# Queries left unnormalised, scores multiplied by the inverse norms, constants in four transfers, a new order of calls

## The chip, the cores and the metric

The kernel runs on the 8 cores of one Trainium2 chip. Each core takes one of 8 sequences of 256 tokens with 128 features through the whole network, and the cores don't talk to each other. The time is that of the slowest core, in microseconds (us) of the device. A core has the engines TensorE (PE), VectorE (DVE), ScalarE (ACT), GpSimd (POOL) and the queue of SyncE (SP), which issues the transfers. Each engine takes its instructions strictly in the order in which they were written, and waits on semaphores for the others.

## The reference, cut to what matters

```python
x = x + linear_attention(layernorm(x))        # once
for block in (F1, F2):                         # B lies between them
    y = layernorm(x)
    for i in range(6):                         # six layers in each
        y = attn_layer(shift(y), ...) + y
        y = ffn_layer(shift(y), ...) + y
    x = x + y
    if block is F1:
        x = x + B(layernorm(x))                # rms norm, gated sliding window attention

def attn_layer(x, Wqkv, qs, ksc, Wo):          # 16 heads of 64
    q, k, v = split(x @ Wqkv)
    q = q / max(norm(q), 1e-12) * qs
    k = k / max(norm(k), 1e-12) * ksc
    q = q * cos * scale + rotate_half(q) * sin * scale
    k = k * cos / scale + rotate_half(k) * sin / scale
    # windows of 32 queries, each sees its own and the previous 32 keys
    sim = mask(8 * q @ k.T); attn = softmax(sim)
    return (attn @ v) @ Wo
def ffn_layer(x, ...):
    a, gate = split(layernorm(x) @ W1 + b1)
    return a * gelu(gate) @ W2 + b2
```

The norm of a query is one number for each token and head. It can be divided out of the query before the product with the keys, or out of the row of scores after it.

## The kernel before

A unit of work is one tile of 128 tokens in one attention layer with the feed-forward layer behind it: 13 attention layers (6 of F1, B, 6 of F2) by 2 tiles make 26 units, 24 of them with a feed-forward part ("FFN units"). The units run in steps, software-pipelined: in a step PE projects the queries, keys and values of one unit and forms its scores, while the unit before it gets its values (the product with the softmax weights), the output projection and the feed-forward part. The feed-forward result of a unit is the input of the same tile in the next layer, which is projected at the start of the next step. So two steps in a row hold one full layer of a tile. The second tile of a layer also reads the last window of the first: its values have 16 more matmuls (L515) and its weights two more copies (L734). Steps whose values belong to a second tile are called odd here, the others even.

Names and lines, one FFN unit from start to end. Calls j = 0 and 1 handle the keys (two halves of eight heads), j = 2 and 3 the queries; b = 0 and 1 are the same two halves for scores and weights.

- PE `project_qk` L428 fills the banks pj. ACT `take_squares` L694 squares them into sq. DVE `turn` L986 multiplies by the rotary tables into turned. DVE `sum_squares` L942 sums the squares by head.
- DVE `qk_root` (g = 0 keys, g = 1 queries): nine small dependent instructions (L958 to L972, then helpers at L835 and L847) that give the inverse norms rn. Their scratch is the bank tp0 for the keys and the bank sc0 for the queries.
- POOL `turn_add` L1237 adds the two halves of turned into rot; POOL `turn_norm` L1246 multiplies rot by rn, for keys and queries.
- PE `transpose_qk` L454 transposes rot into the banks tp. ACT `drain_qk` copies them to kT (L717, two instructions a call) or qT (L713).
- PE `scores_mask` L465 and `scores` L480 make the scores in sc0 and sc1. DVE `scores_max` L995 and `scores_less_max` L1002 take the maximum off. ACT `exps` L725 writes the weights pr. DVE `weight_sums` L1009 and `invert_sums` L1023 give 1/sum; POOL `normalise` L1211 multiplies; DVE `transpose_weights` L1031 writes prT.
- POOL `place_own` L1224 and ACT `place_before` (L734, L737) copy prT into dense and cross. PE `values` L510 and L515; ACT `outputs` L745; PE `out_proj` L533 (with `add_to_y` L379); ACT `set_mid` L756.
- The layer norm of the middle: PE `mid_centre` L366, ACT `mid_squares` L666, PE `mid_var` (L372, L374), DVE `mid_root` (six small instructions that give rstd) and `mid_keep` L875, PE `mid_spread` L384, DVE `ffn_scale` L1045 and `ffn_offset` L1052.
- PE `ffn_hidden` L547 (two calls), ACT `gelu` L774, DVE `ffn_gated` L1059, PE `ffn_out` (L379, L559), ACT `set_next` L767, which writes the next input x_in.

ACT loads a function table before its first Gelu and again before the next Exp (ACT_TABLE_LOAD at L774 and L725). `project_v` L441 fills a pj bank with values, and `take_v` L702 moves them to v. `between_stacks` is what is done only between F1, B and F2. `keep_busy(n)` L362 is n matmuls on zeros.

What sets the order is the list of calls in each engine's `for step in STEPS:` loop, written by hand, one list an engine; an engine never passes a waiting instruction. The transfers are all issued from SP, in the order of L346, L347 and the loop behind them, long ahead of their use but for the first ones: `early` (the input, the norm constants, identity) and `late` (all other constants). PE's and DVE's `linear_attention` and POOL's tables wait for `late`.

## Time and profile before

| | |
|---|---|
| runs | 623.11, 622.98, 621.20 us; median 622.98 |
| profiled execution, own time | 624.64 us |
| its span on the slowest core (core 5) | 622.8 us |
| spans of the 8 cores | 618.1 to 622.8 us |
| busy on that core | PE 536.3 us (86%), DVE 477.6 (77%), ACT 433.8 (70%), POOL 368.8 (59%) |
| chain that ended last | PE 45%, ACT 15%, POOL 14%, DVE 14%, issue 9%, DMA 2% |
| POOL's multiply by the inverse norms, L1246 | 96 instructions, 99.1 us, 1042 ns each |
| DVE's subtraction of the maximum, L1002 | 52 instructions, 36.4 us, 699 ns each |

Busy time of an engine is the sum of its instructions; the chain of waits is followed back from the last instruction through whatever released each one. The profile belongs to one execution, whose own time is 1.84 us longer than the span of its slowest core.

### The profile page before, as it was taken

How to read it: one execution, taken by the hardware profiler on the slowest of the kernel's cores; microseconds unless marked ns; L12 is line 12 of the kernel's file. 1: busy time of each engine (PE TensorE's matmuls, PEld its weight loads, DVE VectorE, ACT ScalarE, POOL GpSimd, SP SyncE). 2: the span in 40 equal slices, each digit the busy share in tenths (PEclk: the TensorE clock that was granted, in tenths of full speed). 3: DMA queues.
4: the chain of work that ended last, by engine and by line, in shares of the span. 5: the costliest groups of instructions: out<-in, count | busy, mean ns of one | idle time of the engine just before them, and what ended most of it. 6: DMA issues, size and time to landing. Idle time of an engine off the chain costs nothing.

```text
span 622.8 us, 14390 instructions; the slowest of 8 cores (618.1 to 622.8 us)
## 1 busy us (share of the span) xinstructions
PE 536.3 (86%) x5083; PEld 354.7 (57%) x5083; DVE 477.6 (77%) x1262; ACT 433.8 (70%) x850; POOL 368.8 (59%) x471
## 2 busy tenths in 40 slices
PE   6877898899889988988977888998898899889955
PEld 3424575566556655754744645755565567557554
DVE  2468889888888888896245798888889888888842
ACT  1135877977787788776755659778877877797762
POOL 6256577558656955773131765595578558655930
PEclk8878999999999999999999999999999999999968
DMA  8600123022032220210301320230321212100000
GB/s 242 221 2 19 51 69 103 2 99 74 2 104 68 68 67 39 70 68 2 105 10 58 106 68 2 69 104 1 104 70 37 75 63 69 36 2 3 1 7 4
DMA packets 6119, 36.78 MB, mean 59 GB/s; under 512 B 672, under 2 KB 928, under 8 KB 2592
## 3 DMA queue, kind: packets, MB, share of 16 engines
q1 hardware_dynamic: 6048, 35.86, 17.6%
q8 instruction: 41, 0.67, 0.5%
q14 instruction: 30, 0.25, 0.1%
HBM read 35.73 MB, written 0.13 MB: 58 GB/s over the span
## 4 chain that ended last, share of the span: by engine, by line
PE 45%; ACT 15%; POOL 14%; DVE 14%; issue 9%; DMA 2%; POOLq 0%; ACTq 0%; DVEq 0%; SPq 0%
PE tp L454 7%; PE pj L441 6%; POOL dense L1224 6%; PE sc L480 5%; ACT L725 5%; PE pj L428 5%; PE mm L533 4%; ACT pr L725 4%; POOL rot L1237 4%; PE mm L547 3%; DVE sums L1009 3%; DVE turned L986 3%; PE pv L510 3%; POOL rot L1246 3%; DVE prT L1031 2%
## 5 line engine op out<-in xcount | busy, mean ns | idle before, releaser
L1211 POOL TENSOR_TENSOR pr<-pr,rs 128x512 f32<-128x512 f32 x52 | 54.0, 1042 | 190.2 <-DVE rs L1023 190.2
L428 PE MATMUL pj<-attn_w,x_in 128*128 128x512 f32 x192 | 108.6, 654 | 48.0 <-DVE turned L986 25.9
L1237 POOL TENSOR_TENSOR rot<-turned 128x512 f32<-128x512 f32 x96 | 121.1, 1271 | 18.9 <-DVE turned L986 15.9
L986 DVE TENSOR_TENSOR turned<-pj,tabs 128x1024 f32<-128x1024 f32 x96 | 116.3, 1211 | 4.8 <-ACT sq L694 3.0
L1246 POOL TENSOR_TENSOR rot<-rot,rn 128x512 f32<-128x512 f32 x96 | 99.1, 1042 | 10.7 <-DVE rn L847 7.0
L1224 POOL COPY dense<-prT 32x256 f32<-32x256 f32 x208 | 81.8, 393 | 9.6
L428 PEld LDWEIGHTS pj<-attn_w,x_in 128*128 128x128 f32 x192 | 29.5, 192 | 96.6 <-DVE turned L986 51.6
L694 ACT ACTIVATE sq<-pj 128x512 f32<-128x512 f32 x96 | 57.4, 598 | 24.9 <-PE pj L428 23.7
L737 ACT ACTIVATE dense<-prT 32x256 f32<-32x256 f32 x156 | 64.6, 414 | 7.2 <-DVE prT L1031 5.3
L454 PE MATMUL tp<-early_sb,rot 128*128 128x128 f32 x416 | 62.8, 278 | 6.5 <-POOL rot L1246 6.4
L717 ACT ACTIVATE kT<-tp 64x512 f32<-64x512 f32 x104 | 61.2, 589 | 7.4 <-PE tp L454 6.2
L942 DVE TENSOR_REDUCE ssq<-sq 128x8 f32<-128x512 f32 x96 | 64.1, 667 | 0.2 <-ACT sq L694 0.2
L480 PE MATMUL sc<-kT,qT 128*32 128x128 f32 (+1 forms) x1664 | 56.2, 269 | 3.1 <-ACT qT L713 2.1
L454 PEld LDWEIGHTS tp<-early_sb,rot 128*128 128x128 f32 x416 | 46.7, 141 | 20.5 <-POOL rot L1246 18.9
L995 DVE TENSOR_REDUCE mx<-sc 128x8 f32<-128x512 f32 x52 | 35.9, 691 | 26.9 <-PE sc L480 26.9
L533 PE MATMUL mm<-oT,attn_w 128*128 128x128 f32 x416 | 53.3, 281 | 0.0
L480 PEld LDWEIGHTS sc<-kT,qT 128*32 128x32 f32 x1664 | 42.2, 109 | 15.6 <-ACT qT L713 15.3
L533 PEld LDWEIGHTS mm<-oT,attn_w 128*128 128x128 f32 x416 | 48.4, 191 | 4.4 <-issue 4.3
L441 PE MATMUL pj<-attn_w,x_in 128*128 128x512 f32 x96 | 50.0, 603 | 0.0
L756 ACT ACTIVATE x_mid<-mm 64x128 f32<-64x128 f32 x48 | 13.1, 273 | 42.0 <-PE mm L533 41.4
L510 PEld LDWEIGHTS pv<-dense,v 128*64 128x64 f32 x416 | 24.1, 142 | 31.4 <-issue 31.4
L1009 DVE TENSOR_REDUCE sums<-pr 128x8 f32<-128x512 f32 x52 | 35.1, 675 | 7.4 <-ACT pr L725 7.4
(158 smaller groups left out, 970.5 us busy)
## 6 DMA issues: line engine op xcount, KB each, us to landing
attn_w<-attn_w SPq DMA_DIRECT2D x26, 1024.0 KB, 5.2
ffn_w<-ffn_w SPq DMA_DIRECT2D x12, 533.0 KB, 3.4
late_sb<-late SPq DMA_DIRECT2D x1, 1547.5 KB, 10.6
early_sb<-early SPq DMA_DIRECT2D x1, 321.0 KB, 3.2
out<-out_sb SPq DMA_DIRECT2D x2, 64.0 KB, 1.6
```

The costliest lines, as they stand in the source:

```text
L428: pe.matmul(pj[j % 2][:, :], x, w_qk(layer)[:, j * 512:(j + 1) * 512], start=True, stop=True).then_inc(pj_filled, 1)
L441: pe.matmul(pj[j % 2][:, :], x, w_v(layer)[:, j * 512:(j + 1) * 512], start=True, stop=True).then_inc(pj_filled, 1)
L454: last = pe.transpose(tp[j % 2][:, i * 128:(i + 1) * 128], rot[:, c:c + 128], ident)
L480: last = pe.matmul(out[w * WIN:(w + 1) * WIN, :, CTX - (k1 - k0):], qT[:, c, w * WIN:(w + 1) * WIN], kT[:, c, :, k0:k1], start=False, stop ...
L533: last = pe.matmul(mm_y, w_o(layer)[:, c, :], oT[:, c, :], start=(c == 0 and not is_ffn(m)), stop=(c == HP - 1), skip_group_check=True)
L717: last = act.activation(kT[r, c:c + 4, e, t * 128:(t + 1) * 128], src[r], ACT.Copy)
L737: last = act.activation(dense[up, hs, r], prT[r, hs, 0:WIN], ACT.Copy)
L942: dve.tensor_reduce(ssq[:, j * 8:(j + 1) * 8], by_head(sq[:, j * 512:(j + 1) * 512]), AX_X, ALU.add).then_inc(summed, 1)
L986: dve.tensor_tensor(turned[:, j, :, :].rearrange("p k (h c) -> p k h c", c=DH), by_head(pj[j % 2][:, :]).unsqueeze(1).to_broadcast([128, 2 ...
L1224: last = pool.tensor_copy(dense[r, hs, r], prT[r, hs, WIN:CTX])
L1237: pool.tensor_tensor(dst, by_cos, by_sin[:, :, ::-1, :], ALU.add).then_inc(added, 1)
L1246: pool.tensor_tensor(q, q, rn[:, j * HALF:(j + 1) * HALF].unsqueeze(2).to_broadcast([128, HALF, DH]), ALU.mult).then_inc(rot_done, 1)
```

## The change

1. The inverse norms of the queries are no longer applied by POOL. `turn_norm` is called for the keys alone, and PE transposes the queries as soon as `turn_add` is done. A new DVE call, `scores_scale`, multiplies a half of the scores (PSUM, 128 x 512) by the inverse norms of the queries once the maximum is off, and `exps` waits for it. This is so in the 24 FFN units; B has no such norm. The semaphore rot_done becomes k_done.
2. `early` is cut in two transfers (193 KB with the input and the norm constants, then 128 KB with the two identities), `late` in two (416 KB with the weights and constants of the linear attention, then 1131.5 KB with mask, rotary tables and the rest). PE's wait for the second part of `early` stands ahead of the spreads of the first norm; POOL's tables and DVE's mask copy wait for the second part of `late`. DVE's two casts (identb, maskb) go behind its `linear_attention`.
3. Dummy matmuls are added: 10 ahead of the first transposes, 20 and 4 ahead of the two values calls of the last unit, 5 behind its `mid_var`.
4. The lists of calls are reordered on PE, ACT, DVE and POOL.

The core of the diff:

```diff
-EARLY, EARLY_COLS = layout([("x", T), ("centre", D), ("mean", 1), ("ident", 128), ("spread", 128), ("eps", 1)])
+EARLY, EARLY_COLS = layout([("x", T), ("centre", D), ("mean", 1), ("eps", 1), ("ident", 128), ("spread", 128)])
+EARLY_PART, LATE_PART = EARLY["ident"][0], LATE["mask"][0]
...
-            sp.dma_start(early[:, :], early_dram).then_inc(early_in, 16)
-            sp.dma_start(late[:, :], late_dram).then_inc(late_in, 16)
+            sp.dma_start(early[:, 0:EARLY_PART], early_dram[:, 0:EARLY_PART]).then_inc(early_in, 16)
+            sp.dma_start(early[:, EARLY_PART:], early_dram[:, EARLY_PART:]).then_inc(ident_in, 16)
+            sp.dma_start(late[:, 0:LATE_PART], late_dram[:, 0:LATE_PART]).then_inc(late_in, 16)
+            sp.dma_start(late[:, LATE_PART:], late_dram[:, LATE_PART:]).then_inc(rest_in, 16)
...
             def transpose_qk(n, j):
                 if is_ffn(n):
-                    pe.wait_ge(rot_done, 4 * ffn_unit(n) + j + 1)
+                    if n == 0 and j == 0:
+                        keep_busy(10)
+                    if j < 2:
+                        pe.wait_ge(k_done, 2 * ffn_unit(n) + j + 1)
+                    else:
+                        pe.wait_ge(added, 4 * ffn_unit(n) + j + 1)
...
             def values(m, b):
+                if m == UNITS - 1:
+                    keep_busy((20, 4)[b])
...
             def mid_var(m):
                 norm_var(("ffn", m))
+                if m == UNITS - 1:
+                    keep_busy(5)
...
             def exps(n, b):
-                act.wait_ge(sc_less, 2 * n + b + 1)
+                if is_ffn(n):
+                    act.wait_ge(sc_scaled, 2 * ffn_unit(n) + b + 1)
+                else:
+                    act.wait_ge(sc_less, 2 * n + b + 1)
...
+            def scores_scale(n, b):
+
+                r, x = ffn_unit(n), by_head(sc[b][:, :])
+                dve.wait_ge(sc_less, 2 * n + b + 1)
+                dve.wait_ge(rn_steps[1], QK_STEPS * (r + 1))
+                dve.tensor_tensor(x, x, rn[:, H + b * HALF:H + (b + 1) * HALF].unsqueeze(2).to_broadcast([128, HALF, CTX]),
+                                  ALU.mult).then_inc(sc_scaled, 1)
...
             dve.wait_ge(late_in, 16)
+            linear_attention()
+            dve.wait_ge(ident_in, 16)
             dve.tensor_copy(identb[:, :], ident).then_inc(halved, 1)
+            dve.wait_ge(rest_in, 16)
             dve.tensor_copy(maskb[:, :, :], mask.rearrange("p (t c) -> p t c", t=TILES)).then_inc(halved, 1)
-            linear_attention()
...
             def turn_norm(n, j):
-                pool.wait_ge(rn_steps[j // 2], QK_STEPS * (r + 1))
+                pool.wait_ge(rn_steps[0], QK_STEPS * (r + 1))
...
              for step in STEPS:
+                turn_add(step - 1, 0)
+                turn_add(step - 1, 1)
                 turn_norm(step - 1, 0)
                 turn_norm(step - 1, 1)
                 turn_add(step - 1, 2)
-                turn_norm(step - 1, 2)
                 turn_add(step - 1, 3)
-                turn_norm(step - 1, 3)
```

Three places of the new order matter most.

PE, from the first transposes of a unit to its first scores (an even step of F1; tp0, tp1 banks of transposes, pj0 and pj1 values, pv the variance and then its spread, sc0 and sc1 masks and scores). Before:

```order
L454 MATMUL tp0<-early_sb,rot 128x128 x4
L454 MATMUL tp1<-early_sb,rot 128x128 x4
L366 MATMUL mm<-x_mid,early_sb 128x128
L441 MATMUL pj0<-attn_w1,x_in 128x512
L372 MATMUL pv<-early_sb 128x1
L374 MATMUL pv<-early_sb,csq 128x1
L465 MATMUL sc0<-maskb,identb 128x512
L465 MATMUL sc1<-maskb,identb 128x512
L454 MATMUL tp0<-early_sb,rot 128x128 x4
L441 MATMUL pj1<-attn_w1,x_in 128x512
L384 MATMUL pv<-early_sb,rstd 128x128
L480 MATMUL sc0<-kT,qT 32x128 x16
```

And after:

```order
L463 MATMUL tp0<-early_sb,rot 128x128 x4
L445 MATMUL pj0<-attn_w1,x_in 128x512
L370 MATMUL mm<-x_mid,early_sb 128x128
L463 MATMUL tp1<-early_sb,rot 128x128 x4
L376 MATMUL pv<-early_sb 128x1
L378 MATMUL pv<-early_sb,csq 128x1
L463 MATMUL tp0<-early_sb,rot 128x128 x4
L474 MATMUL sc1<-maskb,identb 128x512
L463 MATMUL tp1<-early_sb,rot 128x128 x4
L474 MATMUL sc0<-maskb,identb 128x512
L388 MATMUL pv<-early_sb,rstd 128x128
L489 MATMUL sc0<-kT,qT 32x128 x16
```

The second values call (pj1) has left this stretch, the last transposes (second tp1 row) have come into it, and the centring of the middle norm now stands behind a values call.

PE, directly behind it, from the hidden matmuls (mm the gate half, pv the other) to the end of the feed-forward part. Before:

```order
L547 MATMUL mm<-xn,ffn_w1 128x128 x2
L547 MATMUL mm<-xn,ffn_w1 85x128
L454 MATMUL tp1<-early_sb,rot 128x128 x4
L547 MATMUL pv<-xn,ffn_w1 128x128 x2
L547 MATMUL pv<-xn,ffn_w1 85x128
L480 MATMUL sc1<-kT,qT 32x128 x16
L379 MATMUL mm<-x_mid,early_sb 64x128 x2
L559 MATMUL mm<-hid,ffn_w1 128x128 x3
```

And after:

```order
L558 MATMUL mm<-xn,ffn_w1 128x128 x2
L558 MATMUL mm<-xn,ffn_w1 85x128
L558 MATMUL pv<-xn,ffn_w1 128x128 x2
L558 MATMUL pv<-xn,ffn_w1 85x128
L489 MATMUL sc1<-kT,qT 32x128 x16
L445 MATMUL pj1<-attn_w1,x_in 128x512
L383 MATMUL mm<-x_mid,early_sb 64x128 x2
L570 MATMUL mm<-hid,ffn_w1 128x128 x3
```

Here the transposes have gone, and the second values call stands ahead of the output of the feed-forward part (L559, now L570).

ACT, from the squares of the middle norm to the next input (kT and qT drains of the transposes, gate the Gelu, pr the exponentials, v the values, x_in the next input). Before:

```order
L666 ACTIVATE csq<-mm 128x128
L717 ACTIVATE kT<-tp 64x4x128 x4
L713 ACTIVATE qT<-tp 128x512
L702 ACTIVATE v<-pj 128x512
L774 ACT_TABLE_LOAD
L774 ACTIVATE gate<-mm,late_sb 128x128
L713 ACTIVATE qT<-tp 128x512
L774 ACTIVATE gate<-mm,late_sb 128x128
L774 ACTIVATE gate<-mm,late_sb 85x128
L725 ACT_TABLE_LOAD
L725 ACTIVATE pr<-sc 128x512
L767 ACTIVATE x_in<-mm,late_sb 64x128 x2
```

And after:

```order
L731 ACTIVATE kT<-tp 64x4x128 x2
L680 ACTIVATE csq<-mm 128x128
L731 ACTIVATE kT<-tp 64x4x128 x2
L727 ACTIVATE qT<-tp 128x512 x2
L791 ACT_TABLE_LOAD
L791 ACTIVATE gate<-mm,late_sb 128x128 x2
L791 ACTIVATE gate<-mm,late_sb 85x128
L742 ACT_TABLE_LOAD
L742 ACTIVATE pr<-sc 128x512
L716 ACTIVATE v<-pj 128x512 x2
L784 ACTIVATE x_in<-mm,late_sb 64x128 x2
```

The squares csq have gone behind the first drain of the keys, both query drains stand ahead of the Gelu, and both copies of the values stand between the first exponential and x_in. On ACT the squares of the second projection also go ahead of the first `place_before`. On DVE `turn` 1 goes ahead of the first sum of squares, the third sum of squares leaves the middle of the keys' root, `turn` 3 goes ahead of the queries' root, and the six steps of `mid_root` are laced with steps 4 to 8 of the queries' root; between F1, B and F2 the first `weight_sums` goes ahead of the sums and norms of `between_stacks`, and the `invert_sums` calls among them.

## Rows read from the trace of the kernel before

**Rows 1.** Busy time by engine in an odd and an even step, cut at first scores.
```profile
196.21:217.77 21.56, 19.46 (x209) 13.55 (x209) 18.50 (x49) 17.28 (x35) 14.47 (x19) 1.00 0.16 50
217.77:238.95 21.18, 18.86 (x177) 12.33 (x177) 18.39 (x48) 16.55 (x33) 14.17 (x19) 1.00 0.24 77
```
**Rows 2.** The chain that ended last, pieces in order of time: start, us, what.
```profile
210.55 0.44 PE sc L515 x16
...
211.35 1.98 PE mm L533 x16
...
216.13 0.51 PE tp L454 x4
216.65 0.86 PE pj L441 x2
217.50 0.22 PE pv L384 x2
...
218.85 0.86 PE mm L547 x6
```
**Rows 3.** ACT in order of time: start, us, engine, line, op, operands, [idle before].
```profile
213.37 0.57 ACT L756 ACTIVATE x_mid<-mm 64x128 f32<-64x128 f32 x2 [1.74 <-PE mm L533]
214.52 0.28 ACT L666 ACTIVATE csq<-mm 128x128 f32<-128x128 f32 x1 [0.58 <-PE mm L366]
214.69 2.40 ACT L717 ACTIVATE kT<-tp 64x512 f32<-64x512 f32 x4
...
223.18 0.75 ACT L767 ACTIVATE x_in<-mm,late_sb 64x128 f32<-64x128 f32 x2
```
**Rows 4.** PE in order of time, the even step.
```profile
228.49 1.09 PE L510 MATMUL pv<-dense,v 128*64 128x128 f32 x16
...
234.78 0.66 PE L454 MATMUL tp<-early_sb,rot 128*128 128x128 f32 x4 [0.24 <-POOL rot L1246]
```
**Rows 5.** POOL in order of time, the even step.
```profile
226.70 3.45 POOL L1224 COPY dense<-prT 32x256 f32<-32x256 f32 x8
230.23 2.50 POOL L1237 TENSOR_TENSOR rot<-turned 128x512 f32<-128x512 f32 x2
232.69 2.04 POOL L1246 TENSOR_TENSOR rot<-rot,rn 128x512 f32<-128x512 f32 x2
```
**Rows 6.** DVE in order of time, from the same two steps.
```profile
209.50 0.18 DVE L968 TENSOR_TENSOR tp<-tp,rn 128x16 f32<-128x16 f32 x1
209.59 0.67 DVE L942 TENSOR_REDUCE ssq<-sq 128x8 f32<-128x512 f32 x1
...
219.63 0.70 DVE L1002 TENSOR_TENSOR sc<-sc,mx 128x512 f32<-128x512 f32 x1
220.85 0.90 DVE L1059 SCALAR_TENSOR_TENSOR hid<-pv,late_sb,gate 128x128 f32<-128x128 f32 x3 [0.52 <-PE pv L547]
```
**Rows 7.** The start, the chain that ended last.
```profile
1.17 10.61 DMA late_sb<-late
```
**Rows 8.** The start, engines in order of time.
```profile
8.58 0.42 DVE L1094 TENSOR_TENSOR a_in<-both_cen,pv 128x256 f32<-128x256 f32 x1 [0.91 <-PE pv L582]
...
11.83 1.12 PE L390 MATMUL pj<-a_in,late_sb 128*64 128x256 f32 x2 [2.95 <-DMA late_sb<-late]
...
14.63 3.32 PE L362 MATMUL tp<-idle_in 128*128 128x512 bf16 x8
```
**Rows 9.** The start, by stretch: columns as rows 1, then granted clock, DMA share, GB/s.
```profile
4.00:8.00 4.00, 3.35 (x20) 2.21 (x19) 1.70 (x9) 0.38 (x1) 2.45 (x3) 1.00 0.87 217
12.00:16.00 4.00, 4.00 (x12) 2.02 (x13) 1.31 (x4) 0.45 (x2) 4.00 (x7) 0.50 0.96 326
```
**Rows 10.** PE in order of time: the first unit, and the last.
```profile
48.89 1.08 PE L480 MATMUL sc<-kT,qT 128*32 128x64 f32 x32 [0.69 <-ACT qT L713]
...
602.46 1.98 PE L510 MATMUL pv<-dense,v 128*64 128x128 f32 x16 [6.36 <-POOL dense L1224]
...
615.00 1.62 PE L547 MATMUL mm<-xn,ffn_w 128*128 128x128 f32 x6 [0.93 <-DVE xn L1052]
```

More of the change, by code:

```diff
@@ L632, in _ @@
             for step in STEPS:
+                between_stacks(step - 3, 0)
+                between_stacks(step - 3, 1)
                 between_stacks(step - 3, 2)
@@ L635, in _ @@
                 project_qk(step - 1, 1)
+                between_stacks(step - 3, 3)
                 project_qk(step - 1, 2)
@@ L638, in _ @@
                 project_qk(step - 1, 3)
-                between_stacks(step - 3, 3)
                 values(step - 2, 1)
@@ L654, in _ @@
                 ffn_hidden(step - 2, 1)
[L655 removed]
                 ffn_hidden(step - 2, 0)
                 scores(step - 1, 1)
+                project_v(step - 1, 1)
                 ffn_out(step - 2)
[L659 to L660 removed]
         @block.scalar
@@ L814, in _ @@
                 exps(step - 1, 0)
+                take_v(step - 1, 0)
+                take_v(step - 1, 1)
                 set_next(step - 2)
@@ L961, in qk_root @@
                 if i == 1:
-                    wait(dve, rot_done, 4 * (r - 1) + 2 * g + 2)
+                    if g == 0:
+                        wait(dve, k_done, 2 * r)
+                    else:
+                        wait(dve, sc_scaled, 2 * r)
                     guess(x, y).then_inc(steps, 1)
@@ L1146, in _ @@
                 qk_root(step, 0, 2)
+                between_stacks(step - 2, 5)
                 qk_root(step, 0, 3)
-                sum_squares(step, 2)
                 qk_root(step, 0, 4)
@@ L1153, in _ @@
                 qk_root(step, 0, 8)
+                sum_squares(step, 2)
+                turn(step, 2)
                 sum_squares(step, 3)
-                turn(step, 2)
+                turn(step, 3)
                 qk_root(step, 1, 0)
@@ L1179, in _ @@
                 scores_less_max(step, 0)
+                scores_scale(step, 0)
                 ffn_gated(step - 1, 0)
                 ffn_gated(step - 1, 1)
+                scores_max(step, 1)
                 ffn_gated(step - 1, 2)
-                scores_max(step, 1)
                 scores_less_max(step, 1)
+                scores_scale(step, 1)
+                weight_sums(step, 0)
                 between_stacks(step - 1, 0)
                 between_stacks(step - 1, 2)
+                invert_sums(step, 0)
                 between_stacks(step - 1, 1)
-                weight_sums(step, 0)
                 between_stacks(step - 1, 3)
+                weight_sums(step, 1)
+                invert_sums(step, 1)
+                transpose_weights(step, 0)
         @block.gpsimd
@@ L1269, in _ @@
                 place_own(step - 1, 1)
-                turn_add(step, 0)
-                turn_add(step, 1)
 def constants():
```

65 lines of the change are left out of this document (28 added, 37 removed).

## The prediction

> **What bounds the kernel now.** I read the busy time by stretch first, cut where a unit's first scores start, since all that follows in a step hangs on them. The odd step took 21.56 us, the even 21.18, and no engine is free: PE 19.5 and 18.9, DVE 18.5 and 18.4, ACT 17.3 and 16.6, with POOL at 14.5 and 14.2 [rows 1]. So this is no kernel in which one engine sets the pace, and work taken from POOL buys nothing by being taken from POOL. The reader is to see that DVE, which gets the work, has about 3 us a step left, in pieces. Next I read the chain of waits. In an odd step it runs through PE from the output projection (211.35) through transposes and values call to the spread at 217.50 and the scores at 217.77 [rows 2]. Last came each engine in order of time. In the even step it is POOL: weights normalised, copies place_own 226.70 to 230.15, two sums, two key norms to 234.73, and only then PE's second transposes, which had waited [rows 4, 5]. On ACT the next input x_in is written from 223.18 to 223.93 [rows 3]. In ACT's list it stands between the two exponentials, so the second, and with it sums, weights and place_own, comes after it.
>
> **The change part by part.** I lay the new lists over the even step, s being the start of its first scores (217.77).
>
> *Query norms.* POOL loses two instructions of 1.02 us each (two in 2.04 [rows 5]). They stood behind the key norms, not in the chain above, so I count nothing for them except where PE waits: it may now transpose queries at once. DVE gains two instructions a unit. The nearest row is the subtraction, same shape and bank, 0.70 us [rows 6]; the bounds are 0.63 (its start-to-start spacing where nothing depends on it, as 219.63 against the next free work, an estimate from its 0.70 less the 0.07 by which neighbours overlap) and 1.04, POOL's time for the same size. I take 0.7, so 24 x 2 x 0.7 = 33.6 us of DVE work. The first, at s+2.6 to s+3.3, falls into the 0.52 us for which DVE waits for the hidden matmuls [rows 6] and is early for the first exponential, which waits for ACT's table until s+4.2. The second ends at s+6.3, and ACT isn't ready for the second exponential before the next input is written, before at s+6.2. So the scales are covered, by ACT; if that cover goes they cost up to 0.7 a step.
>
> *The lacing of the two roots.* Independent small DVE work overlaps: the third sum of squares starts 0.09 us after the start of a 0.18 us step of the root [rows 6], a dependent step 0.21 after. Laced, the six middle steps (some 1.25 us) run under queries' steps 4 to 8 (5 x 0.21); together they need 1.3 instead of 2.3 us: -1.0 a step. With this DVE takes +1.4 - 1.0 - 0.5 (filled idle) = about the same per step. It stays just under the step's length.
>
> *The second values call ahead of the output, the transposes out of the way.* PE: +0.86 - 0.43 (the transposes are the 0.51 less the wait at its start) [rows 2] up to L559. ACT: two copies of 0.5 (one of the four drains that take 2.40 is 0.60; two in a row start some 0.5 to 0.6 apart) come in ahead of x_in, but the Gelu calls start without a drain between them. Both ways x_in comes at s+6.6 to s+6.8 instead of s+6.16; I take +0.5. Queued behind it on ACT are the second exponential, the squares and place_before, and these pass it on: place_own, values and output projection all come 0.5 later.
>
> *From the output projection to the next scores.* In the odd step before, the projection ended at 213.33, s+17.1 [rows 2]; in the even one without the 32 short matmuls L515 (0.44 each call [rows 2]) at s+16.2. Even step after: s+16.8 with the 0.5 and rounding. PE then has transposes 0.43, values call 0.86, centring 0.22, transposes 0.43: s+18.75. ACT: x_mid 0.57, first key drain 1.2 (half of 2.40), squares 0.28, second key drain 1.2 [rows 3]: s+20.05. Then the last transposes, which need that drain, 0.43, a mask 0.23 and the spread 0.22 [rows 2]: scores at s+21.0, 0.1 to 0.2 earlier than before, since POOL's norms (now to s+17.5) and PE overlap. POOL's sums of the queries end at s+20.0, just in time. Odd step: no slack of POOL is there to absorb the 0.5, the projection ends at s+17.6, the second transposes at 19.55, the drain at 20.8, scores at s+21.8 to s+22.0 against 21.56: +0.35. The squares there come 0.28 + 1.2 later than they would ahead of the drain, and the root on DVE waits for them, and behind it steps 4 to 8 of the queries' root, and behind those the mask of sc0, whose bank is their scratch. A pair of steps gives +0.2; 12 pairs: +2.4 us. This is a small difference of large terms: each step may be off by 0.3 either way, from which I keep -7 and +14 as ends (24 x 0.3 and 24 x 0.6).
>
> *The start.* late landed 10.61 us after its issue, and PE stood 2.95 us before the linear attention [rows 7, 8]. Its clock was then 0.50 [rows 9], the lower level, so that eight dummy matmuls took 3.32 us and hid everything behind them until 17.9 [rows 8]. Now 321 + 416 = 737 KB have to be in; at the 217 GB/s of the stretch 4 to 8 [rows 9] that is 2 us behind the 4 us at which early came, so 6 to 7. The linear attention then waits for its input instead, which ends at 9.00 [rows 8]: start at 9.05, 2.8 earlier, at full clock; its three projections take 1.4 instead of 3.0, and the scores wait for DVE and ACT (2.3 us behind the projections, as before) until 12.9 instead of 17.9. Gain 5.0 to 5.3, I take 5.1; bounds 2.8 (clock low all the same) and 5.4. The second part of late lands when all of late did, 11.8, and POOL's tables (8.3 us) end long before they are needed. The two casts move into a wait of DVE behind the linear attention: nothing.
>
> *The first unit.* PE waited for POOL, then ran its transposes slowly. With ten dummies, no query norms and both query transposes ahead of the scores, the second scores no longer wait 0.69 for a drain [rows 10]. Scores come 2 us sooner, 1.4 go to the two scales: -1.0, bounds -2 and 0.
>
> *The end.* The last values call ran at 1.98 us per 16 matmuls after PE had stood 6.36 us [rows 10], against 1.09 at full clock [rows 4]. Warm, the two calls take 1.5 each instead of 2.6, but the second waits for place_own and four dummies (0.9): -1.5. Hidden matmuls 1.62 and as much again, against 0.86 [rows 2, 10]: -1.0. Sum -2.5; bounds -3.5 and, where the twenty dummies run slow (20 x 0.415 = 8.3 against the wait of 6.4), +2.
>
> *Between F1, B and F2*, four steps: weight_sums off the norm's path (0.6), no wait of the second scores for a drain (0.69), against values call and copies in front of the centring. I take -0.35 each, -1.4 in all, bounds -4 and +1.5.
>
> **Sum.** -5.1 - 1.0 - 2.5 - 1.4 + 2.4 = -7.6 us on 624.64, the profiled execution's own time (622.8 span and 1.84 around it): 617.0. The median of the runs is 1.66 under that execution, so 615.4.
>
> **The rivals.**
> *ACT's order costs more (slower).* Place: squares behind a drain, x_in behind two copies, in every FFN unit. Before, ACT reached the squares without anything ahead of them and still waited 0.58 for PE [rows 3]; for it speaks that ACT has only 4 us a step free, against it that the even step has slack on POOL. If even steps lose it too, 0.6 a step: 24 x 0.6 = +14.4 in place of +2.4, so 627.4. It decides from (5.1+1.0+2.5+1.4)/24 = 0.42 us a step on.
> *The same at 0.35 to 0.42 a step* gives back just what start and end bring: 621.5 to 623, no change.
> *The steps shorten.* PE no longer waits for POOL's query norms and DVE's root is laced; should place_own be the only chain left and x_in be as early as before, each step loses 0.3: -7.2 in place of +2.4, 605.8. For it: the waits of PE on POOL [rows 4]. Against: the 0.43 us added in front of L559.
> *The constants come no earlier.* All goes through one queue, and smaller transfers could be slower: without the 5.1, 620.5. Against: 2 us of margin. The Trainium skill (DMA: Bandwidth & Descriptors, Bandwidth) has a rule that speaks for it, to batch transfers to 1 MiB or more for three quarters of peak. By that rule, with half the rate of the rows for the 416 KB, they would land near 9 and still cost nothing; no run so far shows the small transfer.
> *The lacing brings nothing.* Then DVE ends the root 1.0 later, which after its slack costs 0.6 in an even and 1.0 in an odd step, 12 x 1.6 = +19: 634.6. The row on the sum of squares (0.09 after a 0.18 us step, [rows 6]) speaks against it. The Trainium skill (VectorE: DVE Perf Modes, The DRAIN you can't avoid) says that the next operation does not start until the pipe is empty, and excepts operations that are not held; by its first half this rival would hold, and the row decides for the exception.
>
> **How the numbers follow.** What can be told from no change here is about 0.3%, 1.9 us. Forecast 0.48 (its own range 611 to 620), constants no earlier 0.06, shorter steps 0.15: faster, 0.69 together. No change 0.12. ACT's order 0.17 and no lacing 0.02: slower 0.19. The range holds 8 in 10: 607 leaves out half of the shorter steps, 627 half of ACT's rival and the last one.
>
> **What would show it.** In the profile after: the linear attention starting at 9, with a granted clock near 1.00 from 12 to 16; L1032 at 0.7 us, 48 times, with the first exponential not waiting for it; x_in ending 6.6 to 6.8 behind the first scores; even steps of 21.0 and odd ones of 21.9; values of the last unit at 1.1 per 16 matmuls. It is wrong if odd and even steps together are longer than 43.6 or shorter than 42.3, if DVE waits for the middle variance by more than 1 us in even steps too, or if the dummies of the last unit delay its values.

## The result and the profile after

| | before | after |
|---|---|---|
| runs | 5, median 621.66 (621.20 to 623.11) | 5, median 624.80 (624.56 to 625.12) |
| ratio, 95% interval | | 1.0044 (1.0029 to 1.0059) |
| spans of the 8 cores | 618.1 to 622.8 | 621.0 to 622.9 |
| odd step, even step (core 0) | 21.56, 21.19 | 22.30, 21.25 |

The changed kernel is slower by 0.44%, 3.1 us. 615.4, by gains of 7.6, was forecast, and 624.8 lies inside the range of 607 to 627. Some executions are in a slower state, in which the cores of one die or both show a lower granted clock; all medians in this document are of the other executions. The engines do what the diff says: POOL's busy time on core 5 falls from 368.8 to 317.5 us, DVE's rises from 477.6 to 489.4.

The page after, the chain by engine (share of the span), then one group (busy, mean ns, idle before and its releaser):

```profile
PE 65%; DVE 15%; ACT 10%; issue 7%; POOL 1%; DVEq 0%; POOLq 0%; ACTq 0%
...
L432 PE MATMUL pj<-attn_w,x_in 128*128 128x512 f32 x192 | 103.5, 642 | 52.6 <-DVE turned L1006 32.4
```

And the same group before:

```profile
L428 PE MATMUL pj<-attn_w,x_in 128*128 128x512 f32 x192 | 108.6, 654 | 48.0 <-DVE turned L986 25.9
```

POOL has left the chain (14% before, 1% now), and PE's share is up from 45 to 65%. The group is PE's projections. The third projection of a unit goes into the bank of the first, so it waits until DVE's `turn` has read that bank. The projections stood 52.6 us in all, 32.4 of them for `turn`; before it was 48.0 and 25.9.

After, by stretch, as [rows 1]: an odd step, an even one, and the end from the last unit's first scores. The separate line is the same end before. All are core 5:

```profile
191.68:213.99 22.31, 19.68 (x210) 13.70 (x209) 18.95 (x50) 17.44 (x35) 12.20 (x16) 1.00 0.15 49
213.99:235.24 21.25, 18.79 (x177) 12.54 (x176) 18.95 (x50) 16.59 (x33) 12.20 (x16) 1.00 0.24 76
593.75:622.90 29.15, 21.97 (x232) 15.10 (x231) 12.48 (x33) 14.72 (x31) 5.19 (x10) 0.98 0.02 6
```
```profile
590.72:622.80 32.08, 18.99 (x205) 16.50 (x204) 11.51 (x31) 15.09 (x31) 5.84 (x11) 0.77 0.02 5
```

PE is busy nearly as long as before in a step (19.68 against 19.46, 18.79 against 18.86), and the clock is at 1.00 in both: of the 0.75 us that the odd step got longer, 0.53 is waiting. The end gained 2.9 us and shows the clock back at 0.98 from 0.77.

The chain through the odd step after (start, us, what):

```profile
197.65 0.37 issue
198.01 0.37 ACT x_in L784
198.40 0.61 ACT pr L742
199.03 0.70 DVE sums L1038
...
200.50 1.20 DVE turned L1006
...
201.74 1.12 PE pj L432 x2
...
203.10 1.09 PE pv L521 x16
...
207.52 2.00 PE mm L544 x16
...
212.86 0.63 PE tp L463 x4
213.49 0.35 PE sc L474
213.83 0.22 PE pv L388 x2
```

Two things are to be seen. After x_in the chain goes through ACT's second exponential, its sum, a weight transpose and `turn` to the third projection. The odd step before had this chain too, but earlier: x_in ended at s+6.16 and the third projection started at s+9.53, now at s+6.70 and s+10.06. Then the weighting by values starts 0.24 late. The rows of PE and ACT there say why:

```profile
203.10 1.09 PE L521 MATMUL pv<-dense,v 128*64 128x128 f32 x16 [0.24 <-ACT dense L754]
```
```profile
196.34 1.08 ACT L716 ACTIVATE v<-pj 128x512 f32<-128x512 f32 x2
197.62 0.76 ACT L784 ACTIVATE x_in<-mm,late_sb 64x128 f32<-64x128 f32 x2 [0.20 <-PE mm L570]
...
200.53 0.60 ACT L708 ACTIVATE sq<-pj 128x512 f32<-128x512 f32 x1 [0.26 <-PE pj L432]
...
201.58 1.27 ACT L754 ACTIVATE dense<-prT 32x256 f32<-32x256 f32 x3
```

ACT's second square stands ahead of the placing, which ends at 202.85. In the even step ACT has no `cross` copies to make and the wait is absent. The values call starts at s+11.42 in the odd step (203.10 less 191.68), where before it was s+10.72 (206.93 less 196.21).

Where the time went, on core 0, whose clock was at 1.00 in the linear attention of both profiles. The last two columns take the run e1 below (start and end changed, old order) as the base:

| us | before | after | e1 | after less e1 |
|---|---|---|---|---|
| to the second unit's scores | 63.56 | 60.83 | 61.27 | -0.44 |
| ten steady steps of F1 | 213.88 | 217.71 | 213.67 | +4.04 |
| four steps between F1, B and F2 | 95.26 | 97.18 | 95.25 | +1.93 |
| ten steady steps of F2 | 213.75 | 217.74 | 213.72 | +4.02 |
| end | 32.05 | 29.14 | 30.89 | -1.75 |
| span | 618.5 | 622.6 | 614.8 | +7.8 |

The steady steps are the same on all eight cores (213.7 to 214.1 before, 217.6 to 217.9 after) and at a clock of 1.00. The other rows are not: the clock fell in them on some cores and not on others, which is taken up under e1, e5 and e12.

### The profile page after: what moved, and what is told of

The parts are those of the page before. It is cut to its first block, busy times and chain, and to the rows that moved or that the text cites. A ratio compares the mean times of both kernels' runs of the same rounds, so it can differ in the third digit from the quotient of the medians.

```text
span 622.9 us, 14473 instructions; the slowest of 8 cores (621.0 to 622.9 us)
## 1 busy us (share of the span) xinstructions
PE 538.9 (87%) x5122; PEld 357.1 (57%) x5122; DVE 489.4 (79%) x1310; ACT 435.9 (70%) x850; POOL 317.5 (51%) x423
## 4 chain that ended last, share of the span: by engine, by line
PE 65%; DVE 15%; ACT 10%; issue 7%; POOL 1%; DVEq 0%; POOLq 0%; ACTq 0%
PE pj L432 9%; PE mm L544 8%; PE sc L489 8%; DVE turned L1006 5%; PE tp L463 5%; PE pv L521 5%; PE sc L521 4%; PE pj L445 4%; ACT kT L731 4%; PE mm L570 3%; PE mm L558 3%; PE mm L383 3%; DVE sums L1038 3%; PE pv L558 2%; PE sc L474 2%
## 5 line engine op out<-in xcount | busy, mean ns | idle before, releaser
L432 PE MATMUL pj<-attn_w,x_in 128*128 128x512 f32 x192 | 103.5, 642 | 52.6 <-DVE turned L1006 32.4
L432 PEld LDWEIGHTS pj<-attn_w,x_in 128*128 128x128 f32 x192 | 31.4, 193 | 94.6 <-DVE turned L1006 53.1
L463 PE MATMUL tp<-early_sb,rot 128*128 128x128 f32 x416 | 64.2, 276 | 4.4 <-POOL rot L1279 1.0
L959 DVE TENSOR_REDUCE ssq<-sq 128x8 f32<-128x512 f32 x96 | 62.6, 672 | 0.0
L445 PE MATMUL pj<-attn_w,x_in 128*128 128x512 f32 x96 | 51.6, 620 | 0.0
L1279 POOL TENSOR_TENSOR rot<-rot,rn 128x512 f32<-128x512 f32 x48 | 49.1, 1043 | 1.7 <-DVE rn L864 1.7
L1038 DVE TENSOR_REDUCE sums<-pr 128x8 f32<-128x512 f32 x52 | 35.3, 679 | 10.6 <-ACT pr L742 10.6
## 6 DMA issues: line engine op xcount, KB each, us to landing
late_sb<-late SPq DMA_DIRECT2D x1, 1131.5 KB, 10.1
```

The lines of the kernel that those rows point to most:

```text
L432: pe.matmul(pj[j % 2][:, :], x, w_qk(layer)[:, j * 512:(j + 1) * 512], start=True, stop=True).then_inc(pj_filled, 1)
L445: pe.matmul(pj[j % 2][:, :], x, w_v(layer)[:, j * 512:(j + 1) * 512], start=True, stop=True).then_inc(pj_filled, 1)
L463: last = pe.transpose(tp[j % 2][:, i * 128:(i + 1) * 128], rot[:, c:c + 128], ident)
L959: dve.tensor_reduce(ssq[:, j * 8:(j + 1) * 8], by_head(sq[:, j * 512:(j + 1) * 512]), AX_X, ALU.add).then_inc(summed, 1)
```

## The experiments

Each time is a median of two (e4, e7, e8) to nine executions, with its ratio to the kernel before on the same chip. Step lengths are read between first scores on core 0; steady steps agree with core 5 within 0.02.

| us | median | ratio (interval) | first scores, first step | odd, even | four between | end |
|---|---|---|---|---|---|---|
| before | 621.6 | 1 | 43.18, 20.38 | 21.56, 21.19 | 95.26 | 32.05 |
| after | 624.80 | 1.0044 | 38.93, 21.90 | 22.30, 21.25 | 97.18 | 29.1 |
| e1 | 617.64 | 0.9934 (0.9913-0.9955) | 40.88, 20.39 | 21.55, 21.18 | 95.25 | 30.9 |
| e2 | 641.10 | 1.0312 (1.0289-1.0336) | 43.70, 23.30 | 22.14, 21.83 | 95.66 | 32.1 |
| e3 | 625.27 | 1.0058 (1.0035-1.0081) | 39.87, 22.41 | 22.76, 20.91 | 94.04 | 29.3 |
| e4 | 637.47 | 1.0254 (1.0223-1.0284) | 40.89, 22.14 | 22.81, 21.78 | 96.85 | 29.6 |
| e5 | 619.63 | 0.9957 (0.9942-0.9971) | 40.91, 18.80 | 22.29, 21.26 | 93.58 | 29.1 |
| e6 | 621.37 | 0.9998 (0.9983-1.0013) | 42.90, 20.39 | 21.55, 21.18 | 94.84 | 32.3 |
| e7 | 634.80 | 1.0209 (1.0180-1.0239) | 39.86, 22.31 | 22.71, 21.67 | 97.06 | 29.1 |
| e8 | 629.53 | 1.0125 (1.0095-1.0154) | 39.25, 21.76 | 22.21, 21.72 | 97.00 | 29.2 |
| e9 | 623.87 | 1.0034 (1.0017-1.0051) | 39.84, 21.90 | 22.12, 21.25 | 96.21 | 29.1 |
| e10 | 619.70 | 0.9969 (0.9959-0.9979) | 39.46, 22.20 | 22.12, 20.99 | 93.99 | 29.2 |
| e11 | 614.97 | 0.9892 (0.9875-0.9909) | 40.88, 20.38 | 21.55, 21.18 | 94.31 | 28.6 |
| e12 | 620.85 | 0.9988 (0.9978-0.9998) | 40.65, 22.76 | 21.55, 21.18 | 95.25 | 32.2 |

The first step, the four between and the end depend on where the clock fell, so here are all eight cores of the profiled execution (the granted clock of the stretch in brackets):

| us | first step | four between | end |
|---|---|---|---|
| before | 20.4 on two cores (1.00), 21.2 to 21.4 on six (0.92) | 95.2 to 95.3 | 31.8 to 32.3 |
| after | 21.8 to 21.9 on eight (0.92) | 95.0 on one, 95.3 to 95.6 on four, 97.1 to 97.2 on three | 29.1 to 29.2 |
| e1 | 20.4 on five (1.00), 21.2 to 21.4 on three (0.92) | 95.2 to 95.3 | 29.3 to 29.4 on three, 30.9 on five |
| e5 | 18.8 on eight (1.00) | 93.6 to 93.7 | 29.1 to 29.2 |
| e11 | 20.4 on four (1.00), 21.3 to 21.4 on four (0.92) | 94.3 to 94.4 | 28.6 to 28.7 |
| e12 | 21.2 to 21.4 on six (0.92), 22.7 to 22.8 on two (0.85) | 95.2 to 95.3 | 32.0 to 32.2 |

### e1: start and end without the norm and the new order

The kernel before with the four transfers and the dummy matmuls of the diff; queries normalised by POOL, lists in their old order.

> The kernel before, with the transfers in four parts, DVE's casts behind the linear attention and the dummy matmuls of the change, nothing else. Theory (the loss is in the order of calls in the FFN steps, start and end are gains): steps stay 21.56 and 21.18 us, the part behind the last scores falls from 32.1 to 29.1 us, the first scores come 2 to 4 us sooner (7 on a core whose clock fell before), in all 4.5 to 6 us less than before, 616 to 617 us. Rival (the start and end gains are paid back where the early start meets the rest): no more than 2 us less, with longer first steps.

617.64, 3.9 us under before, with the steps as they were; 616 to 617 was expected. Start and end do bring a gain, if less than half of the 8.6 us that the prediction gave to start, first unit and end. All of it and more is lost elsewhere: after is 7.2 us over e1. The dummies ahead of the last values don't always keep the clock: on three cores the end took 29.3, on five 30.9, behind the same wait of 2.04. The last values on core 1 of e1 (core 0 stands under e11, with 1.24):

```profile
595.53 1.09 PE L517 MATMUL pv<-dense,v 128*64 128x128 f32 x16 [2.04 <-POOL dense L1236]
```

### e2: the norm moved, in the old order

```diff
                 scores_less_max(step, 0)
+                scores_scale(step, 0)
...
-                turn_norm(step - 1, 2)
-                turn_norm(step - 1, 3)
```

> The kernel before, with the query norms moved from POOL to DVE's multiplication of the scores and PE's query transposes waiting for the sum only, every list of calls else as before. Theory (the move itself is nearly free, the new order costs): 0.1 to 0.2 us a step, 0 to +5 us in all. Rival (the scale stands in the chain between scores and weights): +0.7 us a step in 24 steps, +17 us.

641.10, the slowest of all: the rival held, with 19.6 us for the 17 expected. Most steps grew by 0.58 and 0.64. The chain (core 0) shows the scale right in it, ahead of the first sums:

```profile
250.41 0.71 DVE sc L1011
...
251.14 0.04 DVE sc L1020
251.18 0.57 issue
251.75 0.69 DVE sums L1026
```

The scale's 0.70 us less the overlap with its neighbour is 0.61 (0.04 and 0.57). Of the 19.6 us, 20 steady steps at 0.6 are 12. Four of them took 22.8 to 23.7, and the first step 23.30. In one of 22.81 the clock fell, behind a wait of 1.55 of the third projection for `turn` (before waited 1.07 in such a place):

```profile
232.00:236.00 4.00, 3.13 (x16) 1.72 (x18) 3.93 (x7) 3.42 (x8) 3.58 (x9) 0.65 0.01 2
```

Without the new order the scale costs nearly all of its time.

### e3: the second values call behind the feed-forward output

The changed kernel with

```diff
-                project_v(step - 1, 1)
                 ffn_out(step - 2)
+                project_v(step - 1, 1)
...
-                take_v(step - 1, 1)
                 set_next(step - 2)
                 between_stacks(step - 2, 0)
                 exps(step - 1, 1)
+                take_v(step - 1, 1)
```

> The changed kernel with the second values call behind the output of the feed-forward part on PE, and ACT's second copy of values behind the second exponential. Theory (x_in comes 0.5 us late because of that call, and every later part of the step with it): x_in ends 6.1 us behind the first scores instead of 6.63, steps of 21.8 and 20.9 us instead of 22.31 and 21.26, the steps between the blocks 1 us shorter each where the norm follows, in all -11 to -13 us, 612 to 614. Rival (ACT's drains behind the output projection set the step whatever comes before): steps unchanged within 0.1, -2 us at most.

Neither theory: even steps 0.34 shorter, odd ones 0.46 longer, the same time in all. The reason is a wait in `set_next`: for a first tile it waits until all six projections of the next unit are in (its input buffer is still being read), and a first tile's feed-forward part ends in an odd step. There x_in now waits for the very call that was put behind (core 5):

```profile
197.32 0.75 ACT L784 ACTIVATE x_in<-mm,late_sb 64x128 f32<-64x128 f32 x2 [0.91 <-PE pj L445]
```

### e4: the last transposes back among the hidden matmuls

```diff
-                transpose_qk(step - 1, 3)
                 scores_mask(step - 1, 0)
...
                 ffn_hidden(step - 2, 1)
+                transpose_qk(step - 1, 3)
```

and ACT's drain of them likewise behind the first Gelu.

> The changed kernel with the last transposes of the queries back between the two hidden calls on PE and their drain behind the first Gelu on ACT. Theory (in odd steps the first scores wait for the second key drain through these transposes): odd steps 0.4 us shorter, even ones 0.1 to 0.3. Rival (the middle norm's root, behind the squares, sets the spread and so the scores): no more than 0.1 in either.

637.47, the opposite of what was expected: both kinds of step 0.5 longer. The first scores don't come earlier, since the mask of sc0 waits for the queries' root, whose scratch is that bank, and the transposes now stand ahead of the feed-forward output:

```profile
217.68 0.38 PE L474 MATMUL sc<-maskb,identb 128*128 128x512 bf16 x1 [0.67 <-DVE rn L864]
```

Having the last transposes and their drain out of that stretch is worth 0.5 us a step.

### e5 and e6: the cost of the scale, the worth of POOL's relief

> The changed kernel without the multiplication of the scores by the inverse norms: the queries stay unnormalised. Theory, new after the run of the norms in the old order (the scale delays the first weight_sums behind it, and with them turn 0, the third projection and all after): each step shorter by 0.5 to 0.7 us, 21.7 and 20.7. Rival, as predicted before (ScalarE isn't ready for the second exponential anyway, the scale is covered): 0.1 or less a step.

> The kernel before with the query norms taken off GpSimd and nothing put in their place: the queries stay unnormalised, the order of calls is the old one. Theory (GpSimd's query norms were off the path): steps of 21.5 and 21.2 us as before, within 0.1. Rival (the query transposes waited for them): 0.3 us or more less in each step.

Both kernels leave out the norm of the queries, so their results aren't those of the reference; only their times are used. e5 kept after's steps to 0.01 us (22.29 and 21.26): in the steady steps the scales are covered completely. The 5.2 us it gained lie where DVE has no feed-forward part of another unit beside the scores: the first step (18.80 against 21.90) and two of the four between the blocks (21.93 and 21.64 against 23.36 and 23.83). After's chain in the last of these, core 0:

```profile
353.02 0.70 DVE mx L1015
...
354.48 0.04 DVE sc L1032
354.52 0.57 issue
355.09 0.69 DVE mx L1015
...
356.54 0.04 DVE sc L1032
356.58 0.57 issue
357.15 0.68 DVE sums L1038
```

The maximum, the subtraction and the scale of both halves stand in a row ahead of the sums and the root of the norm between the blocks, so both scales (2 x 0.61) are in the chain. That is not all of the difference, since on this core the clock fell as well. The same step on core 0 and on core 3 of after:

```profile
351.89:375.72 23.83, 19.97 (x169) 12.54 (x169) 19.39 (x54) 12.93 (x27) 12.28 (x16) 0.93 0.25 77
```
```profile
351.47:374.15 22.68, 18.58 (x170) 11.93 (x170) 19.39 (x54) 12.94 (x27) 12.26 (x16) 1.00 0.24 81
```

Core 3 stayed at 1.00 throughout; there the two steps took 22.30 and 22.68, in e5 21.95 and 21.64. So the scales cost 1.4 us between the blocks, and the falls of the clock on core 0 another 2.2. In e5 the clock fell between the blocks on no core. The first step splits in the same way: in after the third projection starts 9.21 behind the first scores, in e5 7.74, which is the two scales; the calls behind it, two projections and a values call, took 1.90 and 1.88 in after (clock 0.57, shown below) and 1.13 and 1.02 in e5, which is the clock. Whether the scales make the clock fall, by the longer waits of PE, wasn't tested apart. e6 is the counterpart: POOL without the query norms in the old order changes no steady step (21.55 and 21.18) and nothing in the total.

### e7: the squares of the middle ahead of both key drains

```diff
-                project_v(step - 1, 0)
                 mid_centre(step - 2)
+                project_v(step - 1, 0)
...
-                drain_qk(step - 1, 0)
                 mid_squares(step - 2)
+                drain_qk(step - 1, 0)
```

> The changed kernel with the middle norm's centring ahead of the first values call on PE and its squares ahead of the first key drain on ACT. Theory A (the root of the middle norm, released by the squares, sets the first scores of odd steps): odd steps 0.4 us shorter or more, even ones 0.1. Theory B (ACT's row of x_mid, two key drains and the squares sets them through the last transposes, whatever their order): both within 0.15 of before the edit; DVE's wait of 1.45 us for the variance goes all the same.

634.80, both kinds 0.4 longer, which neither theory had. ACT stands until PE has centred, and both key drains come later, with the last transposes behind them:

```profile
214.31 0.28 ACT L680 ACTIVATE csq<-mm 128x128 f32<-128x128 f32 x1 [0.58 <-PE mm L370]
```

The earlier root brings less than the later drains lose: the squares' place between the drains, one of the edits I had feared, is a good one.

### e8: the two roots one after the other

The changed kernel with DVE's six steps of `mid_root` behind steps 4 to 8 of the queries' root instead of laced with them.

> The changed kernel with the middle norm's root behind the queries' root instead of laced with it. Theory A (lacing saves 1.0 us of DVE on the path): even steps 0.5 to 0.9 us longer; odd ones less, since DVE waits for the variance there: 0 to 0.2. Theory B (DVE has slack there and lacing makes the queries' root wait for the variance): no step longer than by 0.1, odd ones shorter.

Even steps 0.47 longer, odd ones 0.09 shorter (there the middle variance comes so late that nothing is lost by waiting for it). DVE in the even step, after and then e8:

```profile
233.37 0.16 DVE L852 TENSOR_SCALAR rstd<-pv 128x1 int32<-128x1 int32 x1 [0.41 <-PE pv L378]
233.44 0.16 DVE L990 TENSOR_SCALAR rn_u<-sc 128x16 f32<-128x16 f32 x1
...
234.53 0.16 DVE L861 SCALAR_TENSOR_TENSOR rstd<-pv,rstd 128x1 f32<-128x1 f32 x1
```
```profile
234.70 0.17 DVE L990 TENSOR_SCALAR rn_u<-sc 128x16 f32<-128x16 f32 x1
...
236.78 0.16 DVE L861 SCALAR_TENSOR_TENSOR rstd<-pv,rstd 128x1 f32<-128x1 f32 x1
```

The first row to the end of the last spans 11 small operations in both: 1.32 us laced and 2.24 apart. The Trainium skill (VectorE: DVE Perf Modes, The DRAIN you can't avoid) says that the next operation waits for the pipe to empty, with an exception for operations that aren't held. The row at 233.44 starts 0.07 after the start of a 0.16 us operation, as by the exception. Lacing is worth 0.92 us of DVE and 0.47 of an even step, and costs 0.09 of an odd one.

### e9 and e10: what in the new order costs

e9, on ACT, with the rest of after:

```diff
-                take_squares(step, 1)
                 place_before(step - 1, 0)
+                take_squares(step, 1)
```

> The changed kernel with one move on ScalarE: the second square of a step stands behind the first placing of values instead of ahead of it. Theory A (in odd steps the weighting by values waits for ScalarE's placing, 0.24 us in the trace of after, and the square ahead of it is what makes it late): odd steps get 0.1 to 0.24 us shorter, 22.30 to 22.1 or 22.2, even steps stay at 21.26; over 12 pairs 1 to 3 us, 622 to 624. Theory B (the third projection has the same wait for turned weights whether or not values come earlier, and the later square delays the root of the middle norm): both kinds of step stay or get up to 0.2 us longer, 625 to 628.

e10 adds e3's move, in steps of one parity only:

```diff
+                if step % TILES == 0:
+                    project_v(step - 1, 1)
                 ffn_out(step - 2)
+                if step % TILES:
+                    project_v(step - 1, 1)
```

> The same move of the square, and with it TensorE's and VectorE's second values projection stands behind the inner projection of the feed-forward in the steps whose feed-forward unit is a second tile only; in the other steps, whose score turning waits for all six projections of the next unit, it keeps its place. Theory A (each kind of step has an own best place for it, as the run with it behind in all steps showed: 0.35 us less in one kind, 0.45 more in the other): even steps at 20.9, odd at 22.1 to 22.3, over 12 pairs 4 to 7 us less than after, 618 to 621. Theory B (the shorter kind borrows from the longer one, so that a pair of steps keeps its length of 43.6 us): no change of a pair, 623 to 625.

e9: odd steps 0.18 shorter, even ones the same, the wait of 0.24 gone. e10: 22.12 and 20.99, 619.70. Its four steps between the blocks are 3.2 us shorter on core 0, but only 1.0 against core 3 of after, which had no fall of the clock either. A pair now takes 43.11 against 43.55. Theory A held in both; these two positions account for 0.44 of the 0.80 us by which after's pairs are longer than the 42.75 of before. No run took the other 0.36 apart; it lies in the order as well, since e5, the new order without the scales, has after's pairs, and e6, without POOL's query norms, has before's.

### e11 and e12: start and end taken apart

> Not the moved norm: the kernel before with the constants in four transfers, the warm-up work ahead of the end, and, of the new order of calls, only VectorE's weight sums, inversions and weight turning around the passage between two stacks and at the end. Theory A (the shorter end of after comes from that order as well: its last stretch is 29.1 us against 30.9 with transfers and warm-up work alone): the last stretch falls to 29.3 to 30, 1 to 1.6 us below the run with transfers and warm-up work alone, 616 to 617. Theory B (the shorter end comes with the norms that GpSimd no longer does): last stretch stays at 30.9, 617.5 to 618.5.

> The kernel before with the constants in four transfers and nothing else. Theory A (the earlier landing is worth what an undisturbed core's start shows, and the warm-up work at the end is worth about 1.2 us by itself): first scores on core 0 at 40.9 to 41.4 instead of 43.2, the last stretch at 32.05 as before, 619 to 620. Theory B (the transfers do all of it, the end moved by its clock and not by the warm-up work): last stretch at 30.9, 618.

e11 is e1 with one piece of DVE's new order:

```diff
                 between_stacks(step - 1, 0)
                 ...
+                weight_sums(step, 0)
...
+                weight_sums(step, 1)
+                invert_sums(step, 1)
+                transpose_weights(step, 0)
```

614.97, 1.1% under before and 9.8 us under after, the fastest version found. Its end is 28.6 us, shorter than the 29.3 to 30 expected for it. The last unit's values, e1 and then e11, core 0:

```profile
595.65 1.24 PE L517 MATMUL pv<-dense,v 128*64 128x128 f32 x16 [2.04 <-POOL dense L1236]
...
598.02 1.49 PE L365 MATMUL tp<-idle_in 128*128 128x512 bf16 x3 [0.33 <-issue]
```
```profile
593.94 1.09 PE L517 MATMUL pv<-dense,v 128*64 128x128 f32 x16 [1.32 <-POOL dense L1236]
...
595.63 0.81 PE L365 MATMUL tp<-idle_in 128*128 128x512 bf16 x3 [0.16 <-POOL dense L1236]
```

The weights are ready 0.7 us earlier (593.94 is 11.02 behind the last first scores, 595.65 was 11.74), PE stands 1.32 us instead of 2.04, and its clock stays up: 0.81 for three dummies against 1.49. This is so on all eight cores of e11 and on three of e1, whose end was 29.3. So of e11's gain at the end over most cores of e1, 0.7 is the earlier weights and 1.6 the clock.

e12 is 0.8 us under before, with an interval that nearly reaches 1. Its first scores come at 40.65 on core 0, 2.5 earlier, as theory A said, and its end stays at 32.2; but the first step takes 22.76 where before's took 20.38, and the whole fell short of the 619 to 620 expected. The stretches 48 to 52 and 52 to 56 of core 0, e12 and then e11:

```profile
48.00:52.00 4.00, 2.58 (x8) 1.08 (x10) 4.00 (x6) 3.49 (x8) 3.63 (x9) 0.62 0.00 0
52.00:56.00 4.00, 4.00 (x24) 2.17 (x22) 2.35 (x11) 1.28 (x3) 3.75 (x5) 0.52 0.01 4
```
```profile
48.00:52.00 4.00, 2.28 (x20) 1.19 (x19) 4.00 (x6) 3.36 (x8) 3.63 (x9) 1.00 0.00 0
52.00:56.00 4.00, 4.00 (x36) 2.90 (x37) 3.73 (x13) 2.00 (x4) 3.77 (x5) 1.00 0.47 127
```

On this core the earlier landing is given back in the clock. Over the eight cores, the second unit's scores came at 63.6 (median) before, 63.3 in e12 and 61.8 in e1. With dummies (e1 and e11) the gain was kept, another 3.2 us in the medians (620.85 less 617.64), of which 1.3 are the end. In the first step the clock was at 1.00 on no core of e12, two of before, five of e1 and four of e11. That the ten dummies ahead of the first transposes are what held it wasn't tried apart.

## Why the prediction was wrong

**The steady steps, forecast +2.4, measured +7.8** (3.83 and 3.99 on core 0). This term is the main miss. Measured are 10 pairs, 0.8 each; the forecast was 0.2 each for 12, which counted the four steps between the blocks here too. Its order of events was right: x_in ended at s+6.70 (198.38 less 191.68) where 6.6 to 6.8 was forecast, the even step's projection at s+16.79 where 16.8 was, and the last key drain near s+20.0, as forecast. Two of its terms were mis-sized. "Place_own, values and output projection all come 0.5 later" is 0.70 in the odd step: ACT's second square, put ahead of its placing, makes PE wait 0.24. That edit stands in the description of the change and has no term in the sum; e9 shows 0.18 a step. And the last stretch behind the drain, transposes 0.43, mask 0.23 and spread 0.22, takes 0.63 + 0.35 + 0.22 = 1.20. I took durations from calls in a running stream, for calls that begin behind a wait. That is 0.3 in both kinds: 21.25 for 21.0, and with the 0.2 of the values 22.3 for 21.8 to 22.0. The 0.3 is read from the chain; no experiment took it apart. The average of 0.40 a step lies in the rival "the same at 0.35 to 0.42". That rival let start and end bring their forecast; they didn't, and the balance tipped to slower. A pair of steps took 43.55, so the sign that was named, a pair longer than 43.6, didn't show.

**The start, forecast -5.1, and the first unit, -1.0.** The page was of core 5, the slowest core of an execution that is 3 us over the median of before. On it the clock was at the lower level from 12 to 16; on five of the other seven cores it wasn't, and the wait there was smaller. The same row on core 0 before:

```profile
11.03 0.65 PE L390 MATMUL pj<-a_in,late_sb 128*64 128x256 f32 x2 [1.68 <-DMA late_sb<-late]
```

and on core 5 after, where the linear attention was forecast for 9.05:

```profile
9.28 0.62 PE L394 MATMUL pj<-a_in,late_sb 128*64 128x256 f32 x2 [0.28 <-DVE a_in L1123]
```

What the row of [rows 8] showed came true on its core, where the second scores came at 60.98 for 67.82. The step that failed was to take it for every run: I subtracted the 1.66 us between this execution and the median at the end of the sum, yet kept in the sum a gain that three cores of that execution had. In the other executions of before on record the slowest core took 618.8 to 621.7, in none 622.8. The median gain of the four transfers alone is 0.8 (e12). The first unit got longer, by 1.5 on core 0 and by 0.5 on the six cores of before that were at a clock of 0.92 there too. "Scores come 2 us sooner" didn't outweigh the scales: both are in its chain, the third projection waited longer, and behind that wait PE ran at its lower level, 1.2 GHz:

```profile
48.14 1.90 PE L432 MATMUL pj<-attn_w,x_in 128*128 128x512 f32 x2 [2.69 <-DVE turned L1006]
```
```profile
48.00:52.00 4.00, 3.86 (x19) 2.05 (x20) 3.83 (x10) 2.14 (x6) 3.65 (x8) 0.57 0.00 0
```

**Between F1, B and F2, forecast -1.4, measured +1.9** on core 0, -0.2 on core 3, whose clock didn't fall. The step "weight sums off the norm's path" was right (e11: -0.9 against e1 on every core), but the scales came into that path, in front of it, for 1.4. "The scales are covered" held in steady steps only (e5) and was carried over to steps without a feed-forward part. The rest is the clock, which has no term in the sum: it fell in the third of these steps on three cores and in the fourth on seven.

**The end, forecast -2.5, measured -2.9.** The number is right, and the bound of +2 for slow dummies didn't come about: the twenty took 4.48 us. Of the cause, only part was right, and that the sum came out is in part luck: dummies alone give 1.2 on five cores and 2.8 on three (e1). It takes the new order of weights, which I hadn't counted there, to have the clock up on all eight (e11).

**Right as well:** the scale at 0.70 (48 of 699 ns); POOL's relief worth nothing (e6); the small transfers early. On that last, the rule to batch transfers of the Trainium skill (DMA: Bandwidth & Descriptors, Bandwidth) spoke for a rival; here 416 KB landed 6.5 us after issue, where late of 1547.5 KB took 10.6, and the linear attention no longer waited for a transfer. Lacing works as forecast on DVE (0.92 for 1.0), but e8 lost only 4.7 us of the 19 that the rival gave it, as odd steps lose nothing by doing without.

## What to carry to other kernels

A gain read off the slowest core of one execution must be looked for on the other cores first: if it is there on three of eight, it can't be counted for every run. The same holds for a loss: of the 1.9 us between the blocks on core 0, none was there on the core whose clock stayed up. An operation is covered only in the stages in which its cover is there, so read the stages without it (first unit, passages between blocks) by themselves. Take start and end edits on their own before a reordering of the loop: here the edits worth 6.6 us (e11) were a few lines, and the large change cost them.

## What the runs showed of the hardware

The granted clock fell to its lower level at places that differ between the cores of one execution, which all run the same code: in the first step of before on six of eight, in the last step between the blocks of after on seven. e12 and e11 have the same waits in their first step on core 0 (1.60 for v, 1.55 for turned), and the clock fell in the one and not in the other; what decides it stays open. What it costs is plain: 1.90 us for two matmuls of 128x512 against 1.13, and up to 2.4 us for a step in which it happens. On core 0 of before it had fallen at 40 to 44, just ahead of the first scores, with PE never standing in that stretch:

```profile
40.00:44.00 4.00, 4.00 (x41) 2.37 (x39) 0.13 (x1) 1.41 (x3) 2.49 (x3) 0.70 0.00 0
```

A matmul call's time in the chain depends on what is ahead of it. Four transposes have rows of 0.60 to 0.64 us in either place, but in a stream they start while the call ahead still runs and lengthen the chain by 0.44 to 0.50, behind a wait by all of the 0.63. The mask behind them, with a row of 0.38, adds 0.22 in a stream and 0.35 behind the transposes that had waited.
